# Scores taken bank by bank, sums opened without clearing, and a part of the last division moved to ScalarE

**Profiler page.** One profiled execution on the slowest core, in us unless ns is written; L12 is line 12 of the kernel. 1 busy time (PEld: TensorE's weight loads), 2 busy tenths in 40 slices (PEclk: granted clock), 3 DMA queues, 4 the chain that ended last, 5 costly groups with the idle time before them and its releaser, 6 DMA issues.

```text
span 435.4 us, 6492 instructions
## 1 busy us (share of the span) xinstructions
PE 415.9 (96%) x2479; PEld 362.2 (83%) x2479; DVE 335.0 (77%) x708; ACT 248.3 (57%) x375; POOL 11.1 (3%) x29
## 2 busy tenths in 40 slices
PE   7999999999999999999999999999999999898990
PEld 6888888889989889889898886887888888767890
DVE  6889798797786787887887377686787985385896
ACT  7684875753845656656656445214677774135950
POOL 1000000000000000000000000102000000000001
PEclk9999999999999999999999999999999999999996
DMA  8968758548267186274383232246556530000001
GB/s 298 362 201 270 259 181 303 169 139 266 103 212 241 62 276 226 99 261 150 108 261 114 74 128 68 73 146 217 148 164 219 166 126 2 0 2 0 2 2 72
DMA packets 25280, 67.15 MB, mean 154 GB/s; under 512 B 2145, under 2 KB 2209, under 8 KB 25249
## 3 DMA queue, kind: packets, MB, share of 16 engines
q1 hardware_dynamic: 25104, 66.71, 46.5%
q10 hardware_dynamic: 144, 0.02, 0.0%
HBM read 65.94 MB, written 0.79 MB: 153 GB/s over the span
## 4 chain that ended last, share of the span: by engine, by line
PE 87%; DVE 7%; ACT 2%; issue 1%; POOL 1%; DMA 0%; POOLq 0%; DVEq 0%; ACTq 0%
PE heads_ps L1396 27%; PE acc_ps L1424 26%; PE heads_ps L1508 11%; PE acc_ps L1448 4%; PE acc_ps L1396 3%; PE misc_ps L1537 2%; PE heads_ps L1569 2%; PE misc_ps L1455 2%; PE heads_ps L1801 1%; PE misc_ps L1478 1%; PE acc_ps L1688 1%; POOL rstd L814 1%; PE acc_ps L1455 1%; PE acc_ps L1544 1%; PE heads_ps L1779 1%
## 5 line engine op out<-in xcount | busy, mean ns | idle before, releaser
L840 DVE TENSOR_TENSOR w_lo<-w_raw,w_hi 128x2304 fp32r<-128x2304 f32 (+1 forms) x48 | 109.4, 2287 | 19.0 <-ACT w_hi L533 19.0
L533 ACT ACTIVATE w_hi<-w_raw 128x2304 fp32r<-128x2304 f32 (+1 forms) x48 | 91.3, 1909 | 18.0 <-PE heads_ps L1396 13.5
L1396 PE MATMUL heads_ps<-w_hi,xt_hi 128*128 128x512 f32 x216 | 63.5, 357 | 0.0
L1396 PE MATMUL heads_ps<-w_hi,xt_lo 128*128 128x512 f32 x216 | 62.1, 350 | 0.0
L1396 PE MATMUL heads_ps<-w_lo,xt_hi 128*128 128x512 f32 x216 | 61.6, 348 | 0.0
L1424 PE MATMUL acc_ps<-w_hi,z_hi 128*128 128x512 f32 x216 | 47.4, 341 | 0.0
L950 DVE SCALAR_TENSOR_TENSOR z<-heads_ps,bias_one,z 128x256 f32<-128x256 f32 x64 | 27.7, 478 | 24.7 <-ACT z L594 24.7
L1424 PE MATMUL acc_ps<-w_lo,z_hi 128*128 128x512 f32 x216 | 46.5, 337 | 0.0
L1424 PE MATMUL acc_ps<-w_hi,z_lo 128*128 128x512 f32 x216 | 46.4, 337 | 0.0
L1424 PEld LDWEIGHTS acc_ps<-w_lo,z_hi 128*128 128x128 f32 x216 | 36.8, 188 | 4.8
L1424 PEld LDWEIGHTS acc_ps<-w_hi,z_lo 128*128 128x128 f32 x216 | 36.8, 188 | 4.8
(11 more groups left out here) (215 smaller groups left out, 676.3 us busy)
## 6 DMA issues: line engine op xcount, KB each, us to landing
w_raw<-in_L_gnn_W SPq DMA_DIRECT2D x32, 1152.0 KB, 5.7
w_raw<-in_L_gnn_W SPq DMA_DIRECT2D x16, 768.0 KB, 4.5
homes<-in_L_gnn_a_src SPq DMA_DIRECT2D x9, 384.0 KB, 4.9
homes<-in_L_gnn_a_dst SPq DMA_DIRECT2D x9, 384.0 KB, 6.1
w_raw<-in_L_gnn_W SPq DMA_DIRECT2D x6, 384.0 KB, 6.1
xb<-in_L_gnn_b SPq DMA_DIRECT2D x6, 384.0 KB, 4.8
homes<-in_L_gnn_att_src SPq DMA_DIRECT2D x4, 256.0 KB, 4.6
homes<-in_L_gnn_att_dst SPq DMA_DIRECT2D x4, 256.0 KB, 5.8
```

The costliest lines, as they stand in the source:

```text
L533: act.activation(w_hi[:, u % SLOTS, 0:size], w_raw[:, u % RAWS, 0:size], ACT.Copy).then_inc(split_hi, 1)
L840: dve.tensor_tensor(w_lo[:, j, 0:size], w_raw[:, u % RAWS, 0:size], w_hi[:, j, 0:size].bitcast(F32), ALU.subtract).then_inc(split_lo, 1)
L1396: ins = pe.matmul(to[:, q:q + size], x_part[:, k, tile_k], w_part[:, o + q:o + q + size], start=opens and not (shared and t == 1 and n == ...
```

**Timings so far.**

| what | value |
|---|---|
| median of 3 runs | 437.07 us |
| profiled execution, its own time | 437.15 us |
| profiled execution, span of the trace | 435.4 us |
| TensorE (PE) busy | 415.9 us, 96% |
| VectorE (DVE) busy | 335.0 us, 77% |
| ScalarE (ACT) busy | 248.3 us, 57% |
| granted TensorE clock, mean | 0.992 |
| share of the chain of work that ended last | PE 87%, DVE 7%, ACT 2% |
| longest single wait of PE for DVE | 1.4 us, for `h_parts` of L862 |
| last aggregation of layer 3 (PE, L1801) | starts at 423.41 us, lasts 1.06 us |

**Computes.**

```python
def gat_layer(x, W, a_s, a_d, b):
    h = (x @ W).reshape(n, H, C)
    e = leaky_relu(sum(h * a_s)[src] + sum(h * a_d)[dst], 0.2)
    e = exp(e - segment_max(e, dst)[dst])
    alpha = e / (segment_sum(e, dst)[dst] + 1e-16)
    return segment_sum(h[src] * alpha, dst) + b

x = layernorm(x + gat_layer(elu(gat_layer(x, W1, ...)), W2, ...))   # layer 0, 8 heads of 768
x = layernorm(x + conv(x))                                          # layer 1
x = layernorm(x + gat_layer(elu(gat_layer(x, W1, ...)), W2, ...))   # layer 2, 4 heads of 512

ft = hv @ W.T                                                       # layer 3, 12 heads of 64
a1, a2 = sum(ft * attn_l), sum(ft * attn_r)
w = exp(leaky_relu(a1[src] + a2[dst]) - m[dst])
agg = segment_sum(w * ft[src], dst) / max(segment_sum(w, dst), 1e-16)
x = layernorm(x + relu(agg + hv @ W_res.T))
```

**Modification.** Five things are changed. The first product of each layer's second step opens its banks itself (`start=True` on the first write to each), and the six matmuls of `clear_sums` are gone. The scores and the split of the second step's sums go by banks: `sum_done` is also signalled after tile 0, part scores are taken of bank 0, the rest behind the next range, and `sum_low` splits 512 columns at a time in place of 768. The copies of ScalarE follow the part scores of each bank. In layer 3, VectorE copies the scores out of each bank first and ScalarE copies the features after it. At the end of layer 3, ScalarE divides the second batch's sums, in 12 instructions of 64 columns, while VectorE, which takes `invert3(1)` before `add3(0, 1)`, adds the first batch's second tile.

```diff
+        def sum_bank(b, part):
+            return part[:, 0, :, :].rearrange("p t d -> p (t d)")[:, b * BANK:(b + 1) * BANK]
...
-                def high_sum(t):
-
-                    act.wait_ge(scores_ready, 2 * T * a + 2 * t + 2)
-                    act.activation(h_hi[:, h_home(a), t, :], acc_ps[:, t * D:(t + 1) * D], ACT.Copy)\
-                        .then_inc(h_copied, 1)
+                def high_sum(b):
+                    if b < 2:
+                        act.wait_ge(part_scored, 2 * n + 2 * b + 2)
+                    if b:
+                        act.wait_ge(scores_ready, 2 * T * a + 2 * b)
+                    act.activation(sum_bank(b, h_hi), acc_ps[:, b * BANK:(b + 1) * BANK], ACT.Copy).then_inc(sum_copied, 1)
                 high_sum(0)
+                high_sum(1)
...
-                        high_sum(1)
+                        high_sum(2)
...
-                    act.wait_ge(ft3_done, 2 * t + b + 1)
+                    act.wait_ge(score3_ready, 2 * t + b + 1)
...
+            low, high = batches3[1]
+            act.wait_ge(rdenom3_ready, 2)
+            for t in range(T):
+                for h in range(low, high):
+                    ins = act.activation(y[:, t, h * C3:(h + 1) * C3], sums_ps(h, h + 1)[:, t, 0, 0:C3], ACT.Copy,
+                                         scale=rdenom3[:, t, h:h + 1])
+                ins.then_inc(scaled3, 1)
...
+            def sum_low(a, b):
+                dve.wait_ge(sum_copied, 3 * seconds.index(a) + b + 1)
+                dve.tensor_tensor(sum_bank(b, h_lo), acc_ps[:, b * BANK:(b + 1) * BANK],
+                                  sum_bank(b, h_hi).bitcast(F32), ALU.subtract).then_inc(sum_lo_ready, 1)
             def second_scores(a):
                 n = seconds.index(a)
                 vectors = att_vec[:, a % 2, :, :]
-                shared = slice(0, D - BANK)
-                rest = slice(D - BANK, D)
+                split = D - BANK
                 dve.wait_ge(vec_landed[a % 2], 32 * (a // 2 + 1))
-                dve.wait_ge(sum_done, T * n + 1)
-                for e in range(2):
-                    dve.tensor_tensor_reduce(product[:, e, shared], acc_ps[:, D:2 * BANK], vectors[:, e, shared],
-                                             1.0, 0.0, ALU.mult, ALU.add, part_score[:, e:e + 1]).then_inc(part_scored, 1)
-                for e, score in enumerate((score_src, score_dst)):
-                    dve.wait_ge(part_scored, 2 * n + e + 1)
-                    dve.tensor_tensor_reduce(product[:, e, :], acc_ps[:, 0:D], vectors[:, e, :],
-                                             1.0, 0.0, ALU.mult, ALU.add, score[:, 0:1]).then_inc(scores_ready, 1)
-                h_low(a, 0)
-                dve.wait_ge(sum_done, T * (n + 1))
-                for e, score in enumerate((score_src, score_dst)):
-                    dve.wait_ge(scores_ready, a * 2 * T + e + 1)
-                    dve.tensor_tensor_reduce(product[:, e, rest], acc_ps[:, 2 * BANK:3 * BANK], vectors[:, e, rest],
-                                             1.0, part_score[:, e:e + 1], ALU.mult, ALU.add, score[:, 1:2])\
-                        .then_inc(scores_ready, 1)
+                def part(t, cols, at):
+                    for e in range(2):
+                        if t:
+                            dve.wait_ge(part_scored, 4 * n + e + 1)
+                        dve.tensor_tensor_reduce(product[:, e, cols], acc_ps[:, at], vectors[:, e, cols], 1.0, 0.0,
+                                                 ALU.mult, ALU.add, part_score[:, t, e:e + 1]).then_inc(part_scored, 1)
+                def rest(t, cols, at):
+                    for e, score in enumerate((score_src, score_dst)):
+                        dve.wait_ge(part_scored, 4 * n + 2 * t + e + 1)
+                        if t:
+                            dve.wait_ge(scores_ready, a * 2 * T + e + 1)
+                        dve.tensor_tensor_reduce(product[:, e, cols], acc_ps[:, at], vectors[:, e, cols], 1.0,
+                                                 part_score[:, t, e:e + 1], ALU.mult, ALU.add, score[:, t:t + 1])\
+                            .then_inc(scores_ready, 1)
+                dve.wait_ge(sum_done, 3 * n + 1)
+                part(0, slice(0, BANK), slice(0, BANK))
+                dve.wait_ge(sum_done, 3 * n + 2)
+                rest(0, slice(BANK, D), slice(BANK, D))
+                part(1, slice(0, split), slice(D, 2 * BANK))
+                sum_low(a, 0)
+                sum_low(a, 1)
+                dve.wait_ge(sum_done, 3 * n + 3)
+                rest(1, slice(split, D), slice(2 * BANK, 3 * BANK))
...
-                h_low(a, 1)
+                sum_low(a, 2)
...
-                    dve.wait_ge(ft3_ready, 2 * t + b + 1)
-                    ins = dve.tensor_copy(score3[:, t, :, b * HG:(b + 1) * HG].rearrange("p e (k c) -> p e k c", c=2),
-                                          wide_ps(t, b)[:, :, P:WIDE].rearrange("p k (e c) -> p e k c", e=2))
-            ins.then_inc(score3_ready, 1)
+                    dve.wait_ge(ft3_done, 2 * t + b + 1)
+                    dve.tensor_copy(score3[:, t, :, b * HG:(b + 1) * HG].rearrange("p e (k c) -> p e k c", c=2),
+                                    wide_ps(t, b)[:, :, P:WIDE].rearrange("p k (e c) -> p e k c", e=2))\
+                        .then_inc(score3_ready, 1)
...
-            def scale3(b, t):
-                hs, cols, sums = sums_of(b)
-                dve.wait_ge(rdenom3_ready, b + 1)
+            def scale3(t):
+                hs, cols, sums = sums_of(0)
+                dve.wait_ge(rdenom3_ready, 1)
...
-                    scale3(0, 0)
-                    scale3(0, 1)
+                    scale3(0)
+                    scale3(1)
             add3(0, 0)
+            invert3(1)
             add3(0, 1)
-            invert3(1)
-            for t in range(T):
-                scale3(1, t)
             for t in range(T):
                 add3(1, t)
                 variance(3, t)
...
+                                opens = i == 0 and k == 0 and z_part is z_hi and w_part is whi
                                 ins = pe.matmul(acc_ps[:, t * D + q:t * D + q + size],
                                                 z_part[:, k, t * P:(t + 1) * P], w_part[:, o + q:o + q + size],
-                                                start=False, stop=False, skip_group_check=True)
+                                                start=opens and not (t == 1 and q == 0), stop=False,
+                                                skip_group_check=True)
...
-                    if t == 1:
-                        ins.then_inc(sum_done, 1)
+                    ins.then_inc(sum_done, 1)
...
-            def clear_sums():
-                for b in range(3):
-                    pe.matmul(acc_ps[:, b * BANK:(b + 1) * BANK], zeros[:, :],
-                              xt_hi[:, 0:2, :].rearrange("p k n -> p (k n)"), start=True, stop=False,
-                              skip_group_check=True)
...
-                pe.wait_ge(h_lo_ready, T * parts_of(a) + 1)
+                pe.wait_ge(sum_lo_ready, 3 * seconds.index(a) + 1)
...
+                pe.wait_ge(sum_lo_ready, 3 * seconds.index(a) + 2)
...
-                pe.wait_ge(h_lo_ready, T * (parts_of(a) + 1))
+                pe.wait_ge(sum_lo_ready, 3 * seconds.index(a) + 3)
...
-                if (t, k) == (0, KD - 1):
-                    pe.wait_ge(h_copied, T)
-                    clear_sums()
...
-            clear_sums()
```

More of the change, by code:

```diff
@@ L149, in gnn_kernel @@
         rdenom = sb("rdenom", [P, T])
-        part_score = sb("part_score", [P, 2])
+        part_score = sb("part_score", [P, T, 2])
         with nc.sbuf_tensor("at", [P, T, N], F32) as at:
@@ L263, in gnn_kernel @@
         h_lo_ready = sem("h_lo_ready")
+        sum_copied = sem("sum_copied")
+        sum_lo_ready = sem("sum_lo_ready")
         scores_ready = sem("scores_ready")
@@ L524, in high_half @@
                     elif g == H0 - 1:
-                        act.wait_ge(sum_done, T)
+                        act.wait_ge(sum_done, 3)
                     elif g < H0 and j == 0:
@@ L855, in low_tile @@
                 ins.then_inc(tile_lo_ready, 1)
-            def whole_ps(a, t):
-                return h_ps(L0, a, t) if a < H0 else acc_ps[:, t * D:(t + 1) * D]
             def h_low(a, t):
                 dve.wait_ge(h_copied, a * T + t + 1)
-                dve.tensor_tensor(h_lo[:, h_home(a), t, :], whole_ps(a, t), h_hi[:, h_home(a), t, :].bitcast(F32),
+                dve.tensor_tensor(h_lo[:, h_home(a), t, :], h_ps(L0, a, t), h_hi[:, h_home(a), t, :].bitcast(F32),
                                   ALU.subtract).then_inc(h_lo_ready, 1)
@@ L899, in scores @@
                     if a in parted:
-                        h = whole_ps(a, t)
+                        h = h_ps(L0, a, t)
                 else:
-                    dve.wait_ge(h_copied, T * (H0 + 1) + turn_of(L2, a - H0 - 1, t))
```

(9 more changed lines are left out.)

**Estimate beforehand.** The prediction took TensorE to bound the kernel, busy for 96% of the span and 87% of the chain that ended last. Its terms, 1.4 + 1.5 + 0.25 + 0.4 + 0.1 = 3.65 us, made 433.4 us, range 432.6 to 434.8.

**Outcome.** The kernel now needs 0.81% less time.

The changed kernel takes 433.3 us (median of 4 runs, 433.01 to 434.3) against 437.12 us before (4 runs, 436.56 to 437.25). The ratio is 0.9919, with a 95% interval of 0.9901 to 0.9937: faster by 0.8%, or 3.8 us. The span of the profiled execution fell from 435.4 to 431.4 us.

What follows compares the result with a forecast made beforehand.

Steps and rivals of the forecast that it cites:

- The six clearing matmuls are on the path: Second-step sums: two sets of three clears, 0.69 us each, are TensorE work in a stretch without idle time; 1.4 us goes.
- Layer 2's scores of the second step: Bank 0's part scores run behind tile 0's product while VectorE idles, so bank 2 is taken up earlier; 1.5 us.
- Layer 0's scores: Second step: bank 2 is taken up at 263.09 against a product ending at 262.77, so only 0.25 us is left.
- Scores copied ahead of features in layer 3: VectorE waits 0.50 us for ScalarE's last feature copy before the last scores, and TensorE waits for these; 0.4 us goes.
- The tail: Kernel's end: VectorE's earlier denominators wait for the last aggregation, ScalarE's twelve divisions hide behind the additions; 0.1 us gained.
- The way to the other side: Strongest contrary case: twelve 0.5 us divisions delay the last additions some 2.5 us, only layer 2's 1.5 us gained; 438.1 us.

**Why the prediction was right.**

The forecast was 433.4 us, in a range of 432.6 to 434.8; the kernel took 433.3 us. The main cause is that the change shortened the chain of work that ends last: TensorE no longer clears sums, it gets the scores from VectorE sooner, and VectorE has less to do at the end. The largest piece is the scoring of the second step's sums bank by bank: with that part alone undone the kernel took 435.28 us, 1.98 us more. Clearing put back alone gave 434.49 us, 1.19 us more, and layer 3 put back alone 434.1 us, 0.8 us more.

- **The six clearing matmuls are on the path, 1.4 us.** Right, somewhat high. TensorE is busy for 96% of the span and has no idle time around the two sets of three; each took 0.69 or 0.70 us from its start to the next product, and putting both back cost 1.19 us. In the traces before and after, 1.29 us of TensorE's lead at the end of layer 2's product is theirs. About 0.1 us is lost on the way: in layer 2 TensorE now begins to spread a head's scores at 315.75, before VectorE has the last of them (316.13), where it used to come after it (317.39 and 317.08). What replaces the clears is a `start` flag on the first write to each bank. The flag leaves out the piece of tile 1 in the bank that tile 0 has already opened. That fits the Trainium skill, "PSUM — Partial Sum Buffer", section "The four PSUM rules": a matmul that opens an accumulation clears the marks that say which elements have been written, in the whole bank and whichever columns it writes itself. No run here tests that rule.
- **Layer 2's scores of the second step, 1.5 us.** Right: VectorE took up bank 2 1.67 us after the product's end before, and 0.14 us after it now, a gain of 1.53 us. TensorE spreads the scores 0.90 us after that take-up in both kernels, so the gain is the chain's. The reason given, bank 0 scored in VectorE's idle time, also held. VectorE was idle for 4.36 us while TensorE finished tile 0's sums and tile 1's part of bank 1. Only the second stretch can be used, since bank 0 is not complete before it: the scoring begins 1.43 us earlier (idle for 2.93 us in place of 4.36). With the same bank-wise pieces, but bank 0's score held back to where the scores used to begin, the idle 4.36 us came back and the lag was 1.47 us; that kernel took 434.74 us, 1.44 us more. So 1.33 of the 1.53 us come from the head start. The smaller pieces, and ScalarE's copy no longer standing in VectorE's way for 0.88 us, bring only 0.2: the scoring in more instructions takes about 2.7 us in place of 2.5, and 1024 columns are split ahead of bank 2 in place of 768, which takes 1.36 us in place of 0.88.
- **Layer 0's scores, 0.25 us.** Right: 0.32 us of lag fell to 0.04. There is less to gain than in layer 2 because the last head has six blocks in place of four: its product over bank 2 lasts from 258.49 to 262.77 us, long enough to cover almost all of the old scoring. With the head start taken away the lag was 0.11 us, so the pieces alone bring 0.21 us of this.
- **Scores copied ahead of features in layer 3, 0.4 us.** Right, somewhat low: 0.53 us. The last bank's scores waited for ScalarE's 384-column copy, and they do not now. From the start of that copy to the start of VectorE's it was 0.52 us (397.53 to 398.05), and this step has left the chain whole. The forecast went by VectorE's wait of 0.50 us and took 0.4 of it without saying why.
- **The tail, 0.1 us.** The direction was right and the size too small: 0.27 us. The forecast gave no working for its 0.1. VectorE gives up two divisions of about 0.5 us each and takes on a wait of 0.73 us for the last aggregation; the wait was forecast, without a size. The rest is in a hand-over. The addition that now follows the reciprocal starts 0.14 us after it, while the division that used to follow had to wait for it and started 0.26 us after it (425.59 to 425.85). ScalarE's divisions did hide: all twelve ran in 2.57 us beside VectorE's work, and the addition that needs the first six began at once when VectorE came free. The tail was never put back by itself; layer 3's two parts together cost 0.8 us, and their lags grew by 0.52 and 0.27 us.
- **The way to the other side, 438.1 us,** asked for two things: that each of the twelve divisions take 0.5 us, and that only layer 2's 1.5 us come through. Neither came. The divisions took 0.2 us each in sequence, and the gains of the clears and of layers 0 and 3 came through.

The five terms summed to 3.65 us against 3.8 us measured: the clears were 0.1 to 0.2 us too high, the two terms of layer 3 together 0.3 us too low. That the total came within 0.1 us of the forecast is in part luck, since these two errors partly cancel.

**What to carry to other kernels.**

When an engine must finish a reduction behind a product, look at what it does before the product's last range: here 4.36 us of idle time stood next to a backlog of 1.67 us, and one earlier signal moved work from one to the other. The idle time is not what can be won. The bound is the stretch between the new signal and the old one, 1.43 us here, and 1.33 us of it arrived; in layer 0, where VectorE then had to wait for the last product, only 0.07 of 0.85 us did. Check that the head start, not the smaller pieces, pays: in layer 2 the pieces alone gave 0.2 us. Where one engine bounds the kernel without idle time, a small service matmul costs about the distance that it puts between its neighbours: two sets of three at 0.69 us each came to 1.2 us of time when they were put back.

**What the runs showed of the hardware.**

The small divisions of ScalarE on sums in PSUM take longer each than they cost in a row. The view of this one line in the changed kernel (count, then shortest, median and longest duration in ns):

```profile
L811 ACT ACTIVATE z<-heads_ps,homes x12: 306/342/388, 421.4 to 423.6; 128x64 f32<-128x64 f32 x12
```

One lasts 342 ns, but all twelve are done in 2.57 us, so each next one starts (2.57 - 0.34) / 11 = 0.20 us after the last: neighbours overlap by 0.14 us. The Trainium skill, "ScalarE: Activation LUTs", section "What ACT_TABLE_LOAD costs", gives 186 ns plus 0.833 ns for each column, 93 ns more for each 128x1 operand, and an overlap of about 93 ns between neighbours. For 64 columns and one such operand, the reciprocal, that is an estimate of 332 ns for one, and of 239 ns from one start to the next. The trace agrees with the first (342 ns) and not with the second: it has 0.20 us, so the measured overlap is the larger one.
